# Where the four value blocks stand in each step of a pipelined attention kernel

## What was changed

The four value blocks of a step stood behind the scores of units 1, 2, 3 and 5, in the order 0, 2, 3, 1. Now blocks 0 and 3 stand behind the scores of unit 1, and blocks 1 and 2 behind those of unit 4. The last block issued, which closes the PSUM accumulation and signals `pv_ready`, is block 2 in place of block 1. The drain after the last step, where the four blocks follow each other, isn't touched.

```diff
-PV_BETWEEN = {1: 0, 2: 2, 3: 3, 5: 1}
-LAST_BLOCK = list(PV_BETWEEN.values())[-1]
+PV_BETWEEN = {1: (0, 3), 4: (1, 2)}
+LAST_BLOCK = list(PV_BETWEEN.values())[-1][-1]
...
                     if s:
                         scores(k, r, u, peeled)
-                    if v and u in PV_BETWEEN:
-                        values(k - 3, (r + 1) % 2, PV_BETWEEN[u])
+                    if v:
+                        for j in PV_BETWEEN.get(u, ()):
+                            values(k - 3, (r + 1) % 2, j)
                     if t:
                         scores_t(k - 2, (r + 2) % 4, u, UNITS * k + u if s else UNITS * NG, not s)
```

## What the kernel has to compute

```python
q, k, v = (x @ W.T + b  for Wq, Wk, Wv)        # per head: 512 x 16
scores = einsum('bhqd,bhkd->bhqk', q, k) / sqrt(16)
scores = where(causal, scores, -inf)
att = softmax(scores, axis=-1)
out = einsum('bhqk,bhkd->bhqd', att, v)
x = layernorm(x + out @ Wo.T + bo)
x = layernorm(x + ffn_int8(x))
```

## Where the time went without the edit

| | |
|---|---|
| median of three runs | 287.07 us (286.59 to 288.3) |
| the profiled execution: its time, its span in the trace | 287.78 us, 286.0 us |
| granted TensorE clock, mean over the span | 0.95 |
| TensorE matmuls (PE), busy | 249.7 us, 87% |
| VectorE (DVE), busy | 206.2 us, 72% |
| ScalarE (ACT), busy | 173.0 us, 60% |
| GpSimd (POOL), busy | 109.9 us, 38% |
| chain that ended last, by engine | PE 72%, DVE 13%, ACT 5%, DMA 5% |
| value blocks (line 444), busy | 47.1 us in 512 matmul records |
| a step in the middle (134.34 to 143.16 us) | PE 8.82 us busy of 8.82, DVE 6.10, ACT 5.91, POOL 3.75 |

### One profiled run, no edit

One profiled execution on the slowest core, in us unless ns is written; L12 is line 12 of the kernel. 1 busy time (PEld: TensorE's weight loads), 2 busy tenths in 40 slices (PEclk: granted clock), 3 DMA queues, 4 the chain that ended last, 5 costly groups with the idle time before them and its releaser, 6 DMA issues.

```text
span 286.0 us, 5277 instructions
## 1 busy us (share of the span) xinstructions
PE 249.7 (87%) x1742; PEld 148.2 (52%) x1744; DVE 206.2 (72%) x334; ACT 173.0 (60%) x254; POOL 109.9 (38%) x188
## 2 busy tenths in 40 slices
PE   2999999989989999999999999999878947396661
PEld 1788888867744544455444555444423835273220
DVE  2556999995888677776767767777875327989983
ACT  5449999900017666667666676666689303666752
POOL 1000000530144344443345443444564580758961
PEclk9999999999999999999999999999999997799555
DMA  5765000192042355433555336654139340001122
GB/s 185 232 205 151 0 1 0 37 228 69 0 99 48 83 131 130 106 75 91 129 128 126 78 89 178 203 138 143 39 117 314 94 145 1 0 0 40 74 97 87
DMA packets 18770, 29.26 MB, mean 102 GB/s; under 512 B 4417, under 2 KB 4929, under 8 KB 18753
## 3 DMA queue, kind: packets, MB, share of 16 engines
q1 hardware_dynamic: 18752, 29.05, 36.4%
HBM read 11.80 MB, written 2.23 MB: 49 GB/s over the span
## 4 chain that ended last, share of the span: by engine, by line
PE 72%; DVE 13%; ACT 5%; DMA 5%; issue 3%; POOL 1%; SPq 1%; DVEq 0%; POOLq 0%
PE slot L369 16%; PE pv L444 14%; PE slot L429 13%; PE slot L410 12%; PE pv L369 5%; PE slot L412 5%; PE mt L369 3%; DMA outsum<-recips 2%; DVE negmax L751 2%; DVE z L889 2%; ACT probs L591 2%; PE slot L513 2%; PE slot L493 2%; DVE z L827 1%; DVE x L844 1%
## 5 line engine op out<-in xcount | busy, mean ns | idle before, releaser
L751 DVE TENSOR_REDUCE negmax<-slot 128x2 f32<-128x1024 f32 (+2 forms) x96 | 97.1, 1044 | 34.0 <-PE slot L412 34.0
L591 ACT ACTIVATE probs<-slot 128x1024 f32<-128x1024 f32 (+1 forms) x96 | 83.9, 885 | 45.0 <-PE slot L429 44.7
L987 POOL TENSOR_SCALAR_AFFINE_SELECT probs<-probs 128x512 f32<-128x512 f32 x64 | 42.3, 663 | 70.7 <-ACT probs L591 70.6
L410 PE MATMUL slot<-kr,qr 96*128 96x512 bf16 (+3 forms) x256 | 59.8, 300 | 0.5 <-DVE negmax L751 0.3
L429 PE MATMUL slot<-qr,kr 99*128 99x512 bf16 (+3 forms) x256 | 50.7, 301 | 1.8 <-DVE negmax L751 1.3
L444 PE MATMUL pv<-probs,v_ring 128*32 128x128 f32 (+3 forms) x512 | 47.1, 444 | 2.2 <-ACT pv_sb L613 1.6
L412 PE MATMUL slot<-mask,ident 128*128 128x128 bf16 x256 | 48.7, 219 | 0.0
L429 PEld LDWEIGHTS slot<-qr,kr 99*128 99x128 bf16 x256 | 17.1, 97 | 37.0 <-DVE negmax L751 20.2
L410 PEld LDWEIGHTS slot<-kr,qr 96*128 96x128 bf16 x256 | 24.9, 97 | 16.5 <-issue 2.6
L412 PEld LDWEIGHTS slot<-mask,ident 128*128 128x128 bf16 x256 | 25.1, 98 | 3.3
L369 PE MATMUL slot<-x_hi,w_hi 128*128 128x512 f32 x48 | 20.0, 417 | 5.6 <-DVE x_lo L700 5.6
(11 more groups left out here) (134 smaller groups left out, 418.5 us busy)
## 6 DMA issues: line engine op xcount, KB each, us to landing
qr<-slots_q SPq DMA_DIRECT2D x32, 192.0 KB, 3.1
kr<-slots_k SPq DMA_DIRECT2D x32, 192.0 KB, 3.3
raw<-in_xT SPq DMA_DIRECT2D x8, 256.0 KB, 3.9
outsum<-pv_sb SPq DMA_DIRECT2D x32, 64.0 KB, 2.8
outsum<-recips SPq DMA_DIRECT2D x8, 256.0 KB
xb<-in_x SPq DMA_DIRECT2D x1, 2048.0 KB, 10.1
out<-res SPq DMA_DIRECT2D x8, 256.0 KB, 2.0
raw<-in_WqT SPq DMA_DIRECT2D x4, 256.0 KB, 3.9
```

Source lines behind the costliest of these rows:

```text
L410: nc.tensor.matmul(o[:, 0:width], qr[r][0:RB, hh, b * L + i * P:b * L + (i + 1) * P], kr[r][0:RB, hh, b * L:b * L + width], start=True, st ...
L591: nc.scalar.activation(o, a, ACT.Exp).then_inc(exp_done, 1)
L751: nc.vector.tensor_reduce(negmax[r % 2][:, s0:s0 + ns, i], a, AX.X, ALU.max, negate=True).then_inc(max_done, 1)
L987: nc.gpsimd.affine_select(out=v, in_=v, compare_op=ALU.is_ge, fill=0.0, base=0, pattern=[[0, S4], [1, P]], channel_multiplier=-1).then_inc ...
```

## On the chip

Change in run time: +1.3%.

The changed kernel takes 291.85 us (median of four runs, 291.15 to 292.11); the kernel before, over all its runs in this comparison, 287.69 us (286.59 to 289.54). The medians lie 4.2 us apart. The ratio of the means is 1.0134, with a 95% interval of 1.0074 to 1.0194: slower by 1.3%. The profiled execution took 291.15 us with a span of 289.4 us; its mean granted clock was 0.956, against 0.950 before. From 80 us to the last transposition of the maxima (208.2 us before, 212.6 us after), where the time is lost, both kernels show 1.00, the upper level of 2.4 GHz, so the clock has no part in that loss.

The account below looks back on a forecast made before the run. TensorE, busy without a gap in the attention steps, sets the pace by its instruction order. Saved work turns idle and a step grows about 0.35 us, 4.6 us over 13, less a few tenths in draining: 291.5 us, range 285.5 to 295.

Parts of the forecast that it names:

- The saving per group: TensorE's value blocks: each separate block costs about 0.22 us besides its columns; two groups for four save about 0.45 us per step.
- The first wait, behind unit 1: Scores of unit 3 wait for the exponential of unit 1 and start at 4.61 us instead of 4.79, block 2 being gone.
- The second wait, which decides: Transposed scores of unit 4 start near 7.4 us, their exponential ends near 9.05, the next step's first scores start near 9.15.
- The sum: Whole kernel: a step grows by about 0.35 us, over 13 full steps 4.6 us, giving 291.5 us.
- the likeliest case: Whole kernel: slower by over 1%, chance 0.66.
- The drain: After the full steps: the two draining steps give back a few tenths of a us, and nothing outside them changes.
- The other side: Steps: exponentials keep ahead, neither wait binds, 0.45 us saved 13 times, about 281 us; faster by over 1% had chance 0.14.

## Review

### Why the prediction was right

The main cause, stated outright: with blocks 1 and 2 behind the scores of unit 4, the transposed scores of that unit start at 7.35 us of a step in place of 6.72, so their exponential ends at 9.02 us in place of 8.37, and the next step's first scores, which write its PSUM slot, stall until 9.08 us; before, they came at 8.73. The proof is in two runs. With that group moved behind unit 5, and nothing else changed, the kernel took 286.7 us in place of 291.85. With that one exponential cut from 1.02 to 0.60 us, by leaving out half of its columns, it took 286.8 us and a step was shorter by exactly those 0.42 us, while the same cut on the kernel before made no measurable difference (ratio 0.9977, interval 0.9947 to 1.0006).

Point by point:

- **The saving per group.** The prediction took 0.22 us as the fixed cost of a separate value block, from two busy times (1.06 us for 512 columns, 0.64 for 256), and 0.45 us for two joins. The traces show 0.47 us. It has two parts. From its start to the next instruction's a group of 640 columns takes 1.22 us, where blocks of 512 and 128 took 1.00 and 0.36: 0.14 us. And each switch into a value block had put 0.09 us more between the last mask matmul and the next instruction (0.15 against 0.06 us). The Trainium skill's page "TensorEngine Tiling (Array Packing)", section "Key Properties", says that changing the tiling mode drains TensorE. That would fit the 0.09 us, since the value blocks fill 32 columns of the array each and their neighbours all 128, but no run here separates a drain from other costs of the switch.
- **The first wait, behind unit 1.** Forecast: the scores of unit 3 start at 4.61 us, held by the exponential of unit 1. Measured: 4.58. Between the end of that exponential and the scores stand 0.06 us, where the prediction had put 0.1 without a row behind it.
- **The second wait, which decides.** Forecast: transposed scores of unit 4 near 7.4 us, exponential over near 9.05, next scores near 9.15. Measured: 7.35, 9.02 and 9.08. What the group adds in this place, less what block 3 took there, was put at 0.84 us (1.27 less 0.43) and is 0.84 us (from the scores of unit 3 to the transposed scores of unit 4: 2.77 us in place of 1.93). The forecast of 9.15 was 0.07 us too long, for the most part by the two hand-overs that it took at 0.1 us each and that are 0.06. The step of the kernel before was taken as about 8.8 us and was 8.73, 0.07 too long as well. The two errors cancel in the growth of a step. So it is partly luck that the growth came out at exactly the forecast 0.35 us; that both waits appeared, and where, is not.
- **The sum.** 13 steps of 0.35 us are 4.6 us; between the first and the last transposition of the maxima the traces show 4.5. The forecast 291.5 us stood on a kernel before of 287.07 us, a growth of 4.4 us; measured are 4.2 us on 287.69. The range was wide enough to hold no change at all, and the interval of the ratio reaches down to 1.0074, so the likeliest case, slower by over 1%, holds for the measured ratio but not for the whole interval.
- **The drain.** The prediction let the last two steps give back a few tenths, with nothing else changed. From the last transposition of the maxima to the first matmul of the output projection the changed kernel takes 12.92 us in place of 13.38, so 0.46 us come back there. Another 0.3 us come back from there to the first residual of the layer norm (16.79 in place of 17.09 us), which the prediction had put at nothing. Both are from one profiled execution of each kernel; what gives them back was not tried, and together they are smaller than the spread between single runs.
- **The other side.** The way to 281 us asked that no wait bind, so that the saved 0.47 us came through in every step. Even with blocks 1 and 2 behind unit 5, where they delay nothing of unit 4, this didn't happen: the step was 8.70 us, against 8.73 before. In that run two stretches of TensorE's order had lost the block that used to fill them. Between the transposed scores of unit 1 and the scores of unit 3 lies the exponential of unit 1: 0.64 us to its start, 1.02 us, and 0.06 us to pass on, 1.72 us in all. Without block 2 TensorE's own work there leaves a gap of 0.24 us (0.41 us from the transposition of the maxima to the scores of unit 3, against 0.17 before). Between the scores of unit 3 and the transposed scores of unit 4 lies the maximum of unit 3; in that run it ends 0.06 us before those transposed scores start, and they start 0.38 us after the start of the last 256-column scores, where in the kernel before it was 0.17. The two gaps make 0.45 us, and the saving is 0.47. With only blocks 0 and 3 grouped, block 2 still fills the first stretch, only the second gap is there (0.35 in place of 0.17 us), and the saving of one join, 0.23 us, shortens the step by 0.04 us (8.69 us).

These gaps belong to the places of the blocks. The hand-overs of the slot that makes both waits add up to about 7.2 us a step, an estimate from four stretches: at the least about 2.05 us from the first scores to the transposed scores of unit 1 (0.76 us to the start of the maximum, about 1.2 for it, 0.06 to pass on), then the 1.72 us above, 1.67 us from the scores of unit 3 to the transposed scores of unit 4 (138.25 to 139.92 us in the run with the group behind unit 5), and 1.73 us from there to the next step's first scores in the changed kernel. That is less than TensorE's own work of 8.26 us (8.73 less 0.47). Whether another place for two groups covers every hand-over, and so keeps the saving, wasn't tried.

That these gaps come back at the same place in every step fits the Trainium skill's "Perfetto Trace Analysis", section "Optimization Strategy": the same gap repeating on the engine that should be saturated can mean that there isn't enough PSUM for the next tile. The runs here show which buffer it is, by the instruction that ends the gap. They also show that the gap before a step's first scores goes with the same three slots, once the group stands behind unit 5; whether a fourth slot would do the same wasn't tried.

Only blocks 0 and 3 grouped took 287.28 us (ratio 0.9979, interval 0.9946 to 1.0012), and only blocks 1 and 2 grouped took 295.5 us (1.0258, 1.0195 to 1.0322). The loss is therefore not the price of grouping. Nor is it the block that closes the accumulation: that is block 2 in the changed kernel and in both runs that took 286.7 and 286.8 us. The loss belongs to the one group that stands on the chain, and with block 3 on the chain as well a step grows to 9.32 us.

### What to carry to other kernels

On an engine that is busy throughout, pulling work together can cost more than it saves. Work with slack, placed between dependent instructions, covers their waits; moved away it leaves them bare, and moved in front of another dependent instruction it delays that one. Here the place mattered more than the fixed cost that a join saves. Before moving a block, write down for each buffer slot who fills and who empties it, and add the block's time to every hand-over that comes behind it in the engine's order; here that sum, from rows of the trace, gave the new step within 0.07 us. To find out whether such a chain binds, shorten one link on an engine that isn't the bottleneck, in both orders: the time moves only where the link is on the path.

### What the runs showed of the hardware

A value block of w columns for four head and batch pairs, each in 32 columns of the array, holds TensorE for 1.00, 0.79, 0.57 and 0.36 us, from its start to the next instruction's, at w of 512, 384, 256 and 128, at the upper clock level (granted clock 1.00). That is about 0.15 us fixed and 0.21 us for each 128 columns, and a join of two blocks saves the fixed part: 1.22 us for 640 columns, as 512 with 128 and as 384 with 256. From the end of an exponential to the matmul that it releases the trace of the changed kernel shows 0.06 us, twice in each step, and from the end of the maximum of unit 3 to the transposed scores that it releases it is 0.06 us too, in the run with the group behind unit 5 (139.86 to 139.92 us).
